# Attention: the two key tiles' probabilities added on GpSimd, the denominators one product a chunk and one unit later

## The edit

GpSimd adds the probabilities of the two key tiles of each chunk into `pair_sum`. The denominators are then four products with `pair_sum` in place of eight with `probs`. They leave `attend` for a function of their own, which TensorE reaches one unit after the value products of the chunk; `av_ready`, on which the division waits, is now raised there. GpSimd's list gets four additions a batch, and its second `expert_low` moves from before `output_low(i, 2)` to after the last addition.

```diff
+        pair_sum = sb("pair_sum", [P, 2, 4, S])
...
+            def add_tiles(i, c):
+                at_least(pool, probs_ready, 8 * i + 2 * c + 2)
+                at_least(pool, av_ready, 4 * i + c - 1)
+                nc.gpsimd.tensor_tensor(pair_sum[:, c % 2, :, :], probs[:, c % 2, 0, :, :], probs[:, c % 2, 1, :, :],
+                                        ALU.add).then_inc(pairs_ready, 1)
+
             def body(i, back=True, next1=True, next2=True):
                 if next1:
                     context_low(i + 1)
+                add_tiles(i, 0)
                 expert_low(nth_half(i))
                 if back:
                     inverse_std(1, i - 1, var2, eps2, rstd2)
+                add_tiles(i, 1)
                 output_low(i, 0)
+                add_tiles(i, 2)
                 output_low(i, 1)
                 if next2:
                     inverse_std(0, i + 2, var1, eps1, rstd1)
+                output_low(i, 2)
+                add_tiles(i, 3)
                 expert_low(nth_half(i) + 1)
-                output_low(i, 2)
                 output_low(i, 3)
...
-                for what in range(2):
-                    for st in range(ST):
-                        for j in range(4):
-                            h = 4 * c + j
-                            left = ones[:] if what else v_nat[:, st, h * HEAD_DIM:(h + 1) * HEAD_DIM]
-                            last = nc.tensor.matmul(av[32 * j:32 * j + 32, what, :], left, probs[:, c % 2, st, j, :],
-                                                    start=(st == 0), stop=(st == ST - 1), tile_position=(0, 32 * j),
-                                                    skip_group_check=True)
+                for st in range(ST):
+                    for j in range(4):
+                        h = 4 * c + j
+                        nc.tensor.matmul(av[32 * j:32 * j + 32, 0, :], v_nat[:, st, h * HEAD_DIM:(h + 1) * HEAD_DIM],
+                                         probs[:, c % 2, st, j, :], start=(st == 0), stop=(st == ST - 1),
+                                         tile_position=(0, 32 * j), skip_group_check=True)
+
+            def denominators(i, c):
+                at_least(pe, pairs_ready, 4 * i + c + 1)
+                for j in range(4):
+                    last = nc.tensor.matmul(av[32 * j:32 * j + 32, 1, :], ones[:], pair_sum[:, c % 2, j, :], start=True, stop=True,
+                                            tile_position=(0, 32 * j), skip_group_check=True)
                 last.then_inc(av_ready, 1)
...
                 attend(i, 0)
                 if more:
                     q_unit(n, 0)
+                denominators(i, 0)
                 scores(i, 2)
                 if back:
                     xn2t_unit(j, 0, more)
...
                 attend(i, 1)
                 if back:
                     gate_unit(j, more)
+                denominators(i, 1)
                 scores(i, 3)
                 if more:
                     q_unit(n, 1)
                 attend(i, 2)
                 if more:
                     k_unit(n, 1)
+                denominators(i, 2)
                 attend(i, 3)
                 if more:
                     v_unit(n, 0)
+                denominators(i, 3)
+                if more:
                     v_unit(n, 1)
```

More of the change, by code:

```diff
@@ L145, in stage_attend @@
                              "gate_ready", "o_high", "part_high_ready"))
-        positive, probs_ready = sem("positive"), sem("probs_ready")
+        positive, probs_ready, pairs_ready = sem("positive"), sem("probs_ready"), sem("pairs_ready")
         w_low, xn_low, stats1, var1, xn_ready, stats2, var2, xn2_ready, x1_ready, bound_ready = (
```

## What the kernel has to compute

```python
scores = jnp.einsum('bqhd,bshd->bhqs', rq, rk) / sqrt(ADIM)
scores = jnp.where(mask[:, None, :, :], jnp.float32(-1e+32), scores)
t = jax.nn.relu(scores + nbias[0])
t = t * t
attn = t / (t.sum(-1, keepdims=True) + IEPS)
o = jnp.einsum('bhqs,bshd->bqhd', attn, rv).reshape(b, q, H * ADIM)
return o @ Wo.T
```

## Where the time went without the edit

| quantity | value |
|---|---|
| median of three runs | 1892.04 us |
| the profiled execution, device time | 1888.05 us |
| its span | 1886.4 us |
| TensorE busy, of the span | 1677.4 us (89%) |
| VectorE / ScalarE / GpSimd busy | 61% / 37% / 38% |
| one batch of attention, first scores to first scores (308.12 to 349.90 us) | 41.8 us |
| TensorE / VectorE / ScalarE / GpSimd busy in it | 38.37 / 30.97 / 26.78 / 17.44 us |
| granted TensorE clock in it, and in the 41.8 us after it | 1.00 and 0.96 of full speed |
| TensorE's waits in it: for ScalarE's `xn_t` copy, for VectorE's `o_all` (2), for VectorE's `xn_t` | 1.5, 1.3, 0.7 us |

### Its profile

How to read it: one execution, slowest core, us unless ns; L and a number is a source line. 1 busy time by engine, 2 the same in 40 slices (tenths; PEclk the granted TensorE clock), 3 DMA queues, 4 the chain that set the end, 5 groups by cost and what they waited for, 6 DMA issues and landing times. The chain is left out here.

```text
span 1886.4 us, 38985 instructions
## 1 busy us (share of the span) xinstructions
PE 1677.4 (89%) x11908; PEld 1388.2 (74%) x11909; DVE 1150.6 (61%) x1797; ACT 694.6 (37%) x1068; POOL 713.1 (38%) x891
## 2 busy tenths in 40 slices
PE   5889999999999986588949999999999999989992
PEld 4677777777777764478937888888888888868882
DVE  4777777777767764799733444444444444437785
ACT  4556656666556653111102222222222222221110
POOL 1444433344333433069412222222222222217776
PEclk9989999999999996689979999999999999999986
DMA  4555555554554455411135445565554555539987
GB/s 175 179 208 193 194 184 205 181 181 172 201 180 168 173 191 194 186 68 68 56 123 173 173 173 178 190 226 174 178 177 172 174 178 205 205 100 333 309 269 223
DMA packets 104523, 343.85 MB, mean 182 GB/s; under 512 B 12544, under 2 KB 14592, under 8 KB 99072
## 3 DMA queue, kind: packets, MB, share of 16 engines
q1 hardware_dynamic: 77216, 211.87, 31.5%
q0 software_dynamic: 27232, 131.09, 20.7%
HBM read 610.30 MB, written 132.12 MB: 394 GB/s over the span
## 5 line engine op out<-in xcount | busy, mean ns | idle before, releaser
L63 PE MATMUL up_ps<-expert_weights,rows_t 128*128 x1728 | 469.0, 409 | 10.7 <-DMA expert_weights<-weights_low 9.5
L63 PEld LDWEIGHTS up_ps<-expert_weights,rows_t 128*128 128x128 f32 x1728 | 305.5, 190 | 65.7 <-issue 15.0
L723 DVE TENSOR_TENSOR probs<-probs,bound 128x1024 f32<-128x1024 f32 x128 | 186.1, 1494 | 93.0 <-ACT probs L545 93.0
L1364 POOL DMA_INDIRECT rows<-xn_rows,token_of_place x144 | 145.5, 1010 | 223.4 <-PE rows_ps L1400 192.7
L63 PE MATMUL down_ps<-expert_weights,hidden_t 128*128 x864 | 222.3, 392 | 1.0 <-DVE hidden_t L1514 1.0
L63 PEld LDWEIGHTS down_ps<-expert_weights,hidden_t 128*128 128x128 f32 x864 | 158.8, 188 | 41.0 <-issue 1.3
L1595 POOL DMA_INDIRECT picked_rows<-sorted_y,place_of x128 | 145.8, 1139 | 71.9 <-issue 37.8
L296 POOL TENSOR_TENSOR expert_part_low<-expert_part,expert_part_high 128x1536 fp32r<-128x1536 f32 x36 | 143.0, 3971 | 70.9 <-ACT expert_part_high L579 70.9
L1470 ACT CAST rows_t<-rows_ps 128x512 fp32r<-128x512 f32 x144 | 84.5, 587 | 220.4 <-PE rows_ps L1400 220.3
L1510 DVE TENSOR_TENSOR hidden<-up_ps,silu_g 128x256 f32<-128x256 f32 x144 | 61.2, 425 | 156.2 <-ACT silu_g L1480 156.2
L301 POOL TENSOR_TENSOR o_t<-o_all,o_t 128x256 fp32r<-128x256 f32 x64 | 47.1, 735 | 280.9 <-ACT o_t L574 280.5
(11 more groups left out here) (188 smaller groups left out, 2779.7 us busy)
## 6 DMA issues: line engine op xcount, KB each, us to landing
expert_weights<-weights_high POOLq DMA_DIRECT2D x144, 1536.0 KB
expert_weights<-weights_low POOLq DMA_DIRECT2D x144, 1536.0 KB
sorted_y<-result SPq DMA_DIRECT2D x144, 256.0 KB, 2.0
expert_part<-in_w_experts SPq DMA_DIRECT2D x36, 768.0 KB, 6.4
weights_high<-expert_part_high SPq DMA_DIRECT2D x36, 768.0 KB, 3.3
weights_low<-expert_part_low SPq DMA_DIRECT2D x36, 768.0 KB, 4.0
ctx_in<-in_ctx_t SPq DMA_DIRECT2D x16, 512.0 KB, 4.0
x_in<-in_x SPq DMA_DIRECT2D x16, 512.0 KB, 5.9
```

Of the source, the lines that this page charges most:

```text
L63: instruction = nc.tensor.matmul(out, left, right, start=(first and n == 0 and k == 0), stop=(last and n == len(pairs) - 1 and k == 2))
L723: nc.vector.tensor_tensor(x, x, bound[:, st:st + 1, :].to_broadcast([P, 4, S]), ALU.min).then_inc(masked, 1)
L1364: pool.indirect_dma_start(rows[:, b % 4, :], None, xn2_rows, bass.IndirectOffsetOnAxis(ap=plan["token"][:, b:b + 1], axis=0), bounds_check ...
```

## Timing with the edit

Run time went up by 9.3%.

The changed kernel took 2067.43 us (median of 4 runs, 2064.44 to 2072.33) against 1892.02 us for the kernel before: a ratio of 1.0935, with a 95% interval of 1.0909 to 1.0961. That is 175.4 us slower, and outside the predicted range of 1925 to 1985 us. The profiled execution has a span of 2062.8 us against 1886.4.

What follows compares the result with a forecast made beforehand. TensorE was taken to set the pace in the attention stage, busy about 39 of 41.8 us a batch. Costs of 1.9 + 2 + 1.3 + 1.4 less 1.9 gave 4.7 us, times 15 some 70 us: 1958 us, range 1925 to 1985.

Steps and rivals of the forecast that it cites:

- the sum of 4.7 us a batch: Attention stage: 1.9 + 2 + 1.3 + 1.4 us of costs less 1.9 us saved, times 15 some 70 us slower.
- the halved products: TensorE, attention stage: half of the 0.97 us a chunk for denominators goes, four times a batch, saving 1.9 us a batch.
- a less busy TensorE may be throttled less: TensorE, attention stage: a possible relief named beside the sum, with no size given.
- The uncovered division before chunk 3: TensorE before chunk 3: the whole 2.7 us up to the next value product is uncovered, about 1.9 us more idle a batch.
- before chunk 1 and around it: TensorE before chunk 1: only two transposes lie in between, and GpSimd's second inverse deviation queues behind an addition; 2 us more.
- a late inverse deviation: GpSimd, before chunk 1: its second inverse deviation queued behind an addition of about 2.7 us, part of the 2 us more.
- before the output projection: GpSimd's large expert subtraction, after its last addition, comes ahead of the last output part the projection needs: 1.3 us of wait.
- The late load of the next expert's weights: The subtraction ends about 12 us later, the expert load lands late, and ScalarE holds the next tokens up: 1.4 us.

## Review

### Why the prediction was wrong

The direction was right, and the time fell short by 109 us (1958 forecast, where the sum of 4.7 us a batch over 15 batches gives some 1962; 2067 measured). The main cause of the outcome is the order on TensorE: with the denominators' products moved one unit later and nothing else changed, the kernel before went from 1890.7 to 2020.3 us, 129.6 us, where the whole change costs 175.4. There is one accumulator, the next value product waits for the division, and the division now begins when the unit that used to cover it has ended. Put back on time for chunks 0 to 2, with the additions kept, the kernel took 1974.2 us instead of 2067.4.

The step that failed is what the sum made of TensorE's busy time. It let it fall by 1.9 us a batch, for the halved products, and said beside it that a less busy TensorE may be throttled less. It is the other way. A batch was to lose 4.7 us and lost 11.16. Of these, 7.05 are idle time (2.57 to 9.62 us). TensorE's busy time rose by 4.10 us (40.46 to 44.56) though the work fell by about 1.2; so some 5.3 us are the same work at the lower clock, whose mean over the batches went from 0.95 to 0.85. Behind a wait of 2.26 us the granted clock was 0.50, and the query projection took 4.59 instead of 2.99 us. When products that nobody reads filled the waits, the mean clock rose to 0.98 and the kernel became 67 us faster, at 2000.3 us, with more to do. Over 16 batches 5.3 us are 85 us, most of the 109 that were missing. The sum had priced waits as if the work between them kept its speed.

Step by step, for one batch:

- The halved products were to give 1.9 us. Value products and denominators of a chunk took 1.86 us from start to start before (336.43 to 338.29); after, 1.00 (357.49 to 358.49) and 0.57 (368.91 to 369.48). That is 0.29 us a chunk, 1.2 us a batch. The value products alone grew from 0.89 to 1.00 us, since a unit on the whole array now follows them and not products on the same column tiles: with the four denominator products put back right behind them, they took 0.89 us again and the denominators 0.55 (412.24, 413.13 and 413.68 us in that trace). The Trainium skill, page TensorEngine Tiling (Array Packing), section Key Properties, says that changing the tiling mode drains the engine; the 0.11 us agree with that.
- The uncovered division before chunk 3 was forecast at 1.9 us more idle, and in the batch that was read the wait was 2.89 instead of 0.94 us. The mechanism was right. The size was luck of the batch: it was the only one of eight in the kernel before with a wait listed there, and it ran at full clock throughout. Over the eight batches the waits for the division grew from 3.3 to 31.4 us, 3.5 us a batch, of which about 2.8 lie before chunk 3.
- About 2 us more were forecast before chunk 1 and around it, by a normalisation that comes late behind an addition. Measured were 1.03 instead of 0.3 us there and 2.26 instead of 1.48 before the gate, 1.5 us in all. The late order alone gives as much: with it and no addition they were 0.95 and 2.35 us. With the additions kept and the order put right the wait before chunk 1 was 1.5 us, behind a normalisation that took 2.1 instead of 1.0 us beside an addition. So the addition does delay this division, by stretching the normalisation and not by a late inverse deviation; in the kernel with both, that delay is not added to the order's.
- 1.3 us were forecast before the output projection, because the large subtraction stands ahead of the last low output. The mean was 11.2 / 8 = 1.4 us, but for another reason: GpSimd had been idle for 3.24 us when it ran that low output. What came late was the last division, behind the bound of the next mask, which took 5.70 instead of 0.48 us while GpSimd worked. With the bound moved to a quiet place it took 0.29 us an instruction, the wait went from 11.2 to 3.0 us in eight batches, and the kernel took 2046.7 us.
- The late load of the next expert's weights was to hold up ScalarE, and through it the next tokens, for 1.4 us. In the eight batches ScalarE has no listed wait for that load. The wait for the low tokens did grow, by 1.5 us (5.4 to 17.4 us in eight batches). A part came with the order (9.1 us with the order alone); for the rest the rows show chunk 1's mask under GpSimd's subtraction (4.57 us at 330.14, against 3.72 before), and no run separated it.

So the idle time was forecast nearly right in sum (6.6 us against 7.05), partly by wrong reasons and with errors that cancel. What the additions cost by themselves is not fully settled: with the denominators of chunks 0 to 2 on time and the bound moved, the kernel still took 1946.3 us, 58 us more than before. The mask of chunk 1 (4.85 us) and the normalisation (2.10 instead of 1.00 us), both stretched beside GpSimd's work, stand in its trace, but no run separated them.

### What to carry to other kernels

Before work is moved behind a unit, ask what that unit was covering: with a single accumulator the way from the last product to the next chunk's first is a chain, and 0.3 us saved on a chunk does not pay for 2.7 us of chain uncovered. Price new waits of 2 us and more on TensorE twice, once as idle time and once as the work behind them at half clock, and take the second price as likely and not as certain: here it came behind most of them. Read a wait from several batches before it goes into a sum, since one batch can be the exception. And an engine with idle time is not free to use: look at what its neighbour on the shared port runs at that moment, since a short instruction there can take as long as the long one beside it.

### What the runs showed of the hardware

- TensorE's granted clock was 0.50 in the 6.13 us behind a wait of 2.26 us, and 1.00 in the same units when products that nobody reads filled that wait.
- The length of the last wait did not decide it alone: with the bound moved, the clock was 1.00 behind a wait of 2.72 us and 0.50 behind one of 2.26 us in the same batch.
- A VectorE `tensor_scalar` of 256 elements, 0.28 us by itself, took up to 3.59 us beside GpSimd, as long as the GpSimd instruction that ran. One of 512 elements, 0.54 us by itself, took 1.62 to 1.65 us beside an addition of 2.4 us.
- Four small products on column tiles (eight records) take 0.57 us from start to start at full clock between units on the whole array, not half of the 0.97 us of eight products (sixteen records), and the value products grew by 0.11 us when a unit on the whole array came behind them.
